# A four-layer Fourier operator on one core: sweeps, mixes and the last layer rearranged, with the field stored in halves

### Which function is being tuned?

```python
def _fourier_layer(v, W1, W2):
    x_ft = jnp.fft.rfft2(v)
    out1 = jnp.einsum('bixy,ioxy->boxy', x_ft[:, :, :M1, :M2], W1)
    out2 = jnp.einsum('bixy,ioxy->boxy', x_ft[:, :, -M1:, :M2], W2)
    out_ft = zeros; out_ft[:, :, :M1, :M2] = out1; out_ft[:, :, Sx - M1:, :M2] = out2
    return jnp.fft.irfft2(out_ft, s=(Sx, Sy))

v = transpose(concat([x, gx, gy], -1) @ p_w + p_b, (0, 3, 1, 2))      # 128 x 32 x 64 x 64
for i in range(4):
    v = _fourier_layer(v, W1[i], W2[i]) + einsum('bcxy,cd->bdxy', v, w_w[i]) + w_b[i]
    v = (v - mean(v, (0, 2, 3))) * rsqrt(var(v, (0, 2, 3)) + 1e-05) * bn_g[i] + bn_b[i]
    if i < 3: v = relu(v)
h = squeeze(einsum('bcxy,cu->bxyu', v, q_w) + q_b)                     # 128 x 64 x 64
h = concat([h, txt], axis=1)
h = h + attention(layernorm(h)); h = h + experts(layernorm(h))         # not touched by the change
```

### What does the change do?

The constants of the inverse transforms are laid out anew, so that the inverse in y multiplies two halves of 64 rows by 128 columns, and the inverse in x writes two halves of 64 rows. The transposes are merged into fewer instructions with contiguous outputs. The modes stay on the chip: GpSimd copies them into the next mix's operand. The sweep keeps three field buffers and another order of products; each group's field is stored in two halves, each behind its own half's eviction, in runs of 2 KB where they were 4 KB. Squares are written in place in PSUM. The last sweep becomes another phase: the final channel product and the projection are multiplied into one vector, so that the field is read once and summed over channels, and the spectral part is projected before its inverse transform. Core of the diff:

```diff
@@ shape_constants @@
-        inv[16 * j + 8:16 * j + 14] = sy[6 * j:6 * j + 6]
-    inv[8] = 0.0
-    idfty = np.kron(np.eye(4), inv)
+        inv[16 * j + 6:16 * j + 12] = sy[6 * j:6 * j + 6]
+    inv[6] = 0.0
+    idfty = np.tile(np.kron(np.eye(2), inv), (2, 1))
...
@@ inverse_x, turn_inverse, turn_spectrum @@
                 rows = slice(64 * j, 64 * j + 64)
-                out = ps[:, 2 * q + j, :].rearrange("p (c t k) -> p t c k", t=2, k=8)[:, t, :, 0:6]
-                ins = nc.tensor.matmul(out, K["idftx"][rows, t, h, :], yt[rows, 2 * q + h, :], start=(h == 0), stop=(h == 1),
-                                       skip_group_check=True)
+                ins = nc.tensor.matmul(ps[64 * h:64 * h + 64, 2 * q + j, 192 * t:192 * t + 192], K["idftx"][rows, t, :],
+                                       yt[rows, :, 2 * q + h, :], start=True, stop=True)
     return ins
 def turn_inverse(nc, st, ps, q):
-    return nc.vector.transpose(st[:, q].rearrange("p x c -> p c x"),
-                               ps[:, 2 * q:2 * q + 2, :].rearrange("p j (c m) -> p c j m", m=16))
+    return nc.vector.transpose(st[:, q].rearrange("p x c -> p c x"), ps[:, 2 * q:2 * q + 2, :].rearrange("p j (m c) -> p c j m", c=C))
 def turn_spectrum(nc, yt, ysb):
-    return nc.vector.transpose(yt[:, :, :].rearrange("p g (c k) -> p k g c", k=6), ysb)
...
@@ mix_phase: later mixes read K["xm"], which the sweep has filled @@
-            for p in range(NP):
-                if p >= 2:
-                    eng.wait_ge(s.xm_v, p - 1)
-                    eng.wait_ge(s.xm_a, p - 1)
-                if first:
+                for p in range(NP):
+                    if p >= 2:
+                        eng.wait_ge(s.xm_v, p - 1)
+                        eng.wait_ge(s.xm_a, p - 1)
                     for k in range(2):
                         for ri in range(2):
                             at = 64 * k + C * ri
...
-        raw = ctx.enter_context(nc.sbuf_tensor(f"m_raw{tag}", [P, 2, 2, PB, HALF], F32))
-        xm = ctx.enter_context(nc.sbuf_tensor(f"m_x{tag}", [P, 2, HALF, B], F32))
-        yo = ctx.enter_context(nc.sbuf_tensor(f"m_y{tag}", [P, 2, B, 32], F32))
-        yx = ctx.enter_context(nc.sbuf_tensor(f"m_yx{tag}", [P, 2, 2, CH], F32))
+        xm = K["xm"]
+        if first:
...
@@ sweep_phase @@
+        v = ctx.enter_context(nc.sbuf_tensor(f"p_v{tag}", [P, 3, PX], F32))
...
+            def load(i):
+                b = i % 3
+                if i >= 3:
+                    eng.wait_ge(u_out[b], 128 * (i // 3))
+                    eng.wait_ge(s.zq_done, 2 * (i - 2))
+                    eng.wait_ge(s.vt_ready, 4 * (i - 2))
...
+            def store(i):
+                b = i % 3
+                for half in range(2):
+                    eng.wait_ge(s.uo_ready, NCH * i + G * half + G)
+                    for a in range(4):
+                        rows, cols = slice(C * a, C * a + C), slice(CH * half, CH * half + CH)
+                        eng.dma_start(V[i].rearrange("(g c) (a m) -> a c g m", g=G, a=4)[a][:, :, cols],
+                                      v[rows, b].rearrange("p (g m) -> p g m", g=G)[:, :, cols]).then_inc(u_out[b], 16)
+            spectrum_in(0)
+            load(0)
+            load(1)
+            spectrum_in(1)
+            for i in range(n):
+                if i < 4:
                     load_weights(eng, s, K, fw, layer + 1, i)
+                if i + 2 < n:
+                    spectrum_in(i + 2)
+                    load(i + 2)
+                store(i)
...
+            for i in range(n):
+                pool.wait_ge(s.sp_ready, i + 1)
+                for j in range(2):
+                    for k in range(2):
+                        nc.gpsimd.tensor_copy(xm[64 * k:64 * k + 64, j, :, G * i:G * i + G].rearrange("p (x k) b -> p x k b", k=6),
+                                              sp[64 * j:64 * j + 64, :, :, 16 * k:16 * k + M1].rearrange("p g k x -> p x k g"))\
+                            .then_inc(s.xm_a, 1)
+                pool.wait_ge(s.xm_a, 4 * i + 4)
+                if i == 3:
+                    pool.wait_ge(s.w_in, 64)
+                if 3 <= i < 3 + PIECES:
+                    for piece in range(2 * (i - 3), 2 * (i - 3) + 2):
+                        turn_weights(pool, s.w_fix, K, piece)
...
+                    nc.scalar.activation(ps[:, e, a, :], ps[:, e, a, :], ACT.Square,
+                                         accum_out=K["zs"][:, at:at + 1]).then_inc(s.sq_done, 1)
...
+            for i in range(n):
+                e = i % 2
+                evict(i, e, 0)
+                evict(i, e, 1)
+                squares(i, 1 - e, 0)
+                squares(i, 1 - e, 1)
...
+            for i in range(n):
+                e = i % 2
+                if i >= 1:
+                    pixels_turn(i - 1, 1)
+                if i >= 2:
+                    modes_turn(i - 2, 1 - e)
+                if i + 1 < n:
+                    spectrum_turn(i + 1)
+                if i >= 1:
+                    rows_turn(i - 1, 1 - e)
+                pixels_turn(i, 0)
+                if i + 1 < n:
+                    inverse_turn(i + 1, e)
+            pixels_turn(n - 1, 1)
+            modes_turn(n - 2, 1)
+            rows_turn(n - 1, 1)
+            modes_turn(n - 1, 0)
...
+            def pixels(i, e, half):
+                b = i % 3
                 if half == 0:
+                    pe.wait_ge(u_in[b], 16 * loads * (i // 3 + 1))
+                for g in range(G):
+                    if half == 1:
+                        pe.wait_ge(s.uo_ready, NCH * i + g + 1)
+                    elif i >= 1:
+                        pe.wait_ge(s.sq_done, NCH * i - G + g + 1)
+                    if g == 0:
+                        pe.nop(nofuse=True)
+                    for a in range(4):
+                        rows, col = slice(C * g, C * g + depth), 1024 * a + CH * half
+                        nc.tensor.matmul(ps[C * a:C * a + C, e, g, :], weights[rows, C * g:C * g + C], v[rows, b, col:col + CH],
+                                         start=True, stop=False, skip_group_check=True)
+                for q in range(2):
+                    pe.wait_ge(s.t_ready, 2 * i + q + 1)
+                    for d in range(2):
+                        for b1 in range(2):
+                            for h in range(2):
+                                x = 16 * b1 + 4 * (2 * half + d)
+                                rows, col = slice(64 * h, 64 * h + 64), 256 * d + 128 * b1
+                                lines = st[rows, q, x:x + 4, :].rearrange("p a c -> p (a c)")
+                                ins = nc.tensor.matmul(ps[:, e, 2 * q + h, col:col + 128], lines, K["idfty"][rows, :],
+                                                       start=False, stop=True, skip_group_check=True)
+                                if d == 1 and b1 == 1:
+                                    ins.then_inc(s.um_done, 1)
+            def channels(i, e, half):
+                if half == 1:
+                    pe.wait_ge(s.uo_ready, NCH * i + NCH)
                 for a in range(4):
+                    if half == 1:
+                        pe.wait_ge(s.sq_done, NCH * i + a + 1)
+                    if a == 0:
+                        pe.nop(nofuse=True)
                     for g in range(G):
+                        rows, col = slice(C * a, C * a + C), 1024 * g + CH * half
+                        ins = nc.tensor.matmul(ps[C * g:C * g + C, e, a, :], K["wbd"][rows, 1, rows], v[rows, i % 3, col:col + CH],
                                                start=True, stop=True)
                 ins.then_inc(s.zq_done, 1)
...
+            spectrum(0, 1)
+            for i in range(n):
+                e = i % 2
+                pixels(i, e, 0)
+                if i >= 1:
+                    y_product(i - 1, 1 - e)
+                pixels(i, e, 1)
+                if i >= 1:
+                    pe.wait_ge(s.a2_ready, 2 * i)
+                channels(i, 1 - e, 0)
+                if i + 1 < n:
+                    spectrum(i + 1, e)
+                channels(i, 1 - e, 1)
+                if i >= 1:
+                    pe.wait_ge(s.t_ready, 2 * i + 4 if i + 1 < n else 2 * i + 2)
+                    x_product(i - 1, e)
+            y_product(n - 1, 1)
+            pe.wait_ge(s.sq_done, NCH * n)
+            x_product(n - 1, 0)
...
@@ last_phase (new, in place of the last field_phase) @@
+            for k in range(n):
+                if k >= NV:
+                    eng.wait_ge(s.px_done, (k - NV) // 2 + 1)
+                eng.dma_start(v[k % NV], V[order[k]]).then_inc(u_in[k % NV], 16)
+            hv = h_img.rearrange("n g (r a m) -> (n g) a r m", r=4, a=4)
+            for a in range(4):
+                eng.wait_ge(s.hq_ready, a + 1)
+                eng.wait_ge(s.hq_ready_v, a + 1)
+                eng.dma_start(hv[:, a], hb[:, 1024 * a:1024 * a + 1024].rearrange("p (r m) -> p r m", r=4)).then_inc(s.hq_out0, 16)
```

(92 more changed lines are left out.)

657 lines of the change are left out of this document (320 added, 337 removed).

### Where does the old version spend its time?

The page is one execution under the profiler, slowest core; times in us unless marked ns, Lnnn a source line. Parts: engine busy times, 40 slices in busy tenths (PEclk is TensorE's granted clock), DMA queues, the critical chain, the costliest instruction groups (busy, mean ns, idle before and its releaser), DMA issues. The chain is left out here.

```text
span 4267.0 us, 109552 instructions
## 1 busy us (share of the span) xinstructions
PE 3385.8 (79%) x46184; PEld 2037.4 (48%) x46184; DVE 2504.0 (59%) x3890; ACT 1884.1 (44%) x3797; POOL 482.7 (11%) x337
## 2 busy tenths in 40 slices
PE   0679999937999993699999649999446778379999
PEld 0256666614666661366666326666312666223333
DVE  4567777736777772677777443333242676545555
ACT  0435555543555553355555344444311011046665
POOL 0331000023300000340000030000001344000000
PEclk7799999968999996899999879999778777689999
DMA  4267676658877774688777545444300221166775
GB/s 132 108 164 174 155 164 155 148 178 266 276 252 256 250 232 141 234 275 262 246 262 247 156 193 192 169 171 179 70 30 25 66 65 46 23 111 121 119 120 97
DMA packets 396803, 696.58 MB, mean 163 GB/s; under 512 B 174481, under 2 KB 317521, under 8 KB 379665
## 3 DMA queue, kind: packets, MB, share of 16 engines
q1 hardware_dynamic: 389282, 686.29, 56.2%
q10 hardware_dynamic: 7088, 3.95, 0.5%
HBM read 397.80 MB, written 292.34 MB: 162 GB/s over the span
## 5 line engine op out<-in xcount | busy, mean ns | idle before, releaser
L807 ACT ACTIVATE p_v<-p_ps,k_scale_bias 128x512 f32<-128x512 f32 x1024 | 787.9, 779 | 897.8 <-PE p_ps L940 839.5
L940 PE MATMUL p_ps<-k_idfty,p_t 128*128 128x256 f32 x4096 | 953.1, 386 | 0.0
L940 PEld LDWEIGHTS p_ps<-k_idfty,p_t 128*128 128x128 f32 x4096 | 757.5, 190 | 308.2 <-issue 214.6
L672 DVE STREAM_TRANSPOSE p_t<-p_ps 128x1024 f32<-128x1024 f32 x256 | 473.3, 1919 | 415.3 <-PE p_ps L665 415.3
L252 DVE STREAM_TRANSPOSE p_vt<-p_v 128x512 f32<-128x512 f32 x768 | 542.7, 711 | 269.9 <-ACT p_v L807 264.2
L815 ACT ACTIVATE p_j<-p_ps 128x512 f32<-128x512 f32 x768 | 447.4, 597 | 140.5 <-PE p_ps L954 140.5
L1859 DVE TENSOR_TENSOR x_ht<-x_ht,x_mask 128x384 f32<-128x384 f32 x512 | 268.5, 556 | 247.5 <-ACT x_ht L1833 245.4
L665 PE MATMUL p_ps<-p_yt,k_idftx 64*128 64x192 f32 x4096 | 374.8, 333 | 21.9 <-issue 21.9
L665 PEld LDWEIGHTS p_ps<-p_yt,k_idftx 64*128 64x128 f32 x4096 | 337.5, 190 | 108.8 <-issue 108.8
L1833 ACT ACTIVATE x_ht<-x_ph,x_b 128x384 f32<-128x384 f32 x576 | 303.1, 577 | 195.5 <-PE x_ph L1880 195.5
L232 PE MATMUL p_ps<-p_vt,k_dfty 32*32 32x512 f32 x6144 | 228.5, 602 | 100.4 <-issue 100.4
(11 more groups left out here) (233 smaller groups left out, 3388.5 us busy)
## 6 DMA issues: line engine op xcount, KB each, us to landing
field<-p_v SPq DMA_DIRECT2D x384, 512.0 KB, 10.6
p_v<-field SPq DMA_DIRECT2D x96, 2048.0 KB
y_spectrum<-m_y SPq DMA_DIRECT2D x24, 2048.0 KB, 7.6
p_y<-y_spectrum SPq DMA_DIRECT2D x128, 384.0 KB, 4.2
x_mask<-expert_weights SPq DMA_DIRECT2D x32, 1536.0 KB, 13.9
x_spectrum<-p_sp SPq DMA_DIRECT2D x384, 72.0 KB
m_raw<-x_spectrum SPq DMA_DIRECT2D x24, 1152.0 KB
k_mixw<-in_L_tok_fw_dram SPq DMA_DIRECT2D x16, 1152.0 KB
```

The lines of the kernel that those rows point to most:

```text
L672: return nc.vector.transpose(st[:, q].rearrange("p x c -> p c x"), ps[:, 2 * q:2 * q + 2, :].rearrange("p j (c m) -> p c j m", m=16))
L807: nc.scalar.activation(v[:, b, at:at + CH], ps[:, half if last_layer else b % 2, g, :], ACT.Identity if last_layer else ACT.Relu, bias=bia ...
L940: ins = nc.tensor.matmul(ps[:, e, g, 256 * d:256 * d + 256], lines, K["idfty"][:, :], start=False, stop=True, skip_group_check=True)
```

### What were the times without the change?

| what | value |
|---|---|
| time, median of 3 runs | 4272.75 us (4268.0 to 4279.57) |
| span of the profiled execution | 4267.0 us |
| PE busy / DVE busy / ACT busy / POOL busy | 79% / 59% / 44% / 11% |
| starts of the four mixes (GpSimd clears their tile) | 102.81, 887.95, 1660.26, 2439.33 us |
| idle time of GpSimd before its first copy in the second mix | 36.53 us |
| 950 to 1600 us, most of a sweep: PE, DVE, ACT, POOL busy | 591.57, 472.70, 347.58, 72.47 us |
| the same stretch: granted clock, DMA share, rate | 0.98, 0.79, 255 GB/s |
| rate of the slices of 5 us, 1300 to 1500 us, in which the DMA engines are 90% busy or more | 269 to 415 GB/s, 363 in two |
| one turn of half the rows, DVE (L257, 1024 columns), 1300 to 1500 us | 1228 ns |
| the x product of one group (L243), from its timeline | 1.77 us |
| accumulator read behind each square | 207 ns; the square itself 597 ns |

### What happened to the run time?

The edit saved 16.0% of the run time.

The changed kernel takes 3594.86 us (median of 4 runs, 3577.56 to 3669.63) against 4271.24 us of the kernel before, run beside it: a ratio of 0.8403, 95% interval 0.8374 to 0.8433. Runs of one kernel differ by up to 2.6%: in the profiles of these kernels the first sweep, unedited, took from 534 to 606 us and the token part behind the last stage from 1223 to 1294, longer the lower their granted clock was, so the experiments are compared by the other two sweeps.

What follows compares the result with a forecast made beforehand. The prediction took TensorE to bound the middle and last sweeps before the change, and a VectorE ring of about 17 us a group after it. 4273 - 240 (sweeps) - 110 (mixes) - 250 (last sweep) = 3673 us, given as 3670, range 3540 to 3810.

Steps and rivals of the forecast that it cites:

- TensorE limits the sweeps, and halving two products frees it: Middle sweeps: TensorE idles only about 1 us of each 19.67 us group; after the change it needs about 15 us.
- a ring through VectorE's turns, about 17 us, closes the group: Middle sweeps: VectorE's row, pixel and inverse turns alternate with TensorE's x product, pixels and y product, about 17 us a group.
- that ring: Middle sweeps: ScalarE's eight evictions and eight squares, some 12.7 us a group, plus about 4 us waiting at bank handovers.
- 240 us from the sweeps: Three sweeps of 96 groups in all: 17.2 us a group, 2.5 us saved on each, 240 us together.
- 110 us from the mixes: Three later mixes no longer read the spectrum back, for which GpSimd waited 36.5 us before their first result: about 110 us saved.
- 250 us from the last stage: Last sweep: 492 us in all before, about 240 us with set-up after reading each group once, 250 us saved.
- the 240: Last sweep's forecast time in us, set-up included: at least 5.8 us a group by transfers, up to 7 at lower clock.
- The way to end slower, a transfer limit by 2 KB stores on three buffers: Sweeps: each reload waits for both stored halves; 24 us a group, about 4330 us total; chance of ending slower 0.02.

### Why was the prediction right?

The forecast was 3670 us with a range of 3540 to 3810; the kernel takes 3594.86 us instead of 4271.24, a ratio of 0.8403 (0.8374 to 0.8433). The main cause is that TensorE's inverse transforms in the three sweeps cost about half and the last sweep no longer computes the field: of 691 us between the two profiles, the three sweeps gave 229.5, the last stage 296.3, the three later mixes with their gaps 172.6 and the token part 3.9, less 11.1 at the start. The forecast's terms were 240, 250 and 110 us. That the kernel is 75 us faster than forecast comes from the last two, which were 46 and 63 us too small.

- *TensorE limits the sweeps, and halving two products frees it.* Right. The y inverse went from 3.72 to 2.06 us a half, the x inverse from 2.87 to 1.76 us. With the y inverse issued twice, 3.76 us of TensorE work a group, the second and third sweeps took 652 instead of 538 us, 3.6 us a group.
- *Not all of it arrives: a ring through VectorE's turns, about 17 us, closes the group.* The length was right, the ring was not. A group that nothing disturbs takes 16.41 us. With the inverse turns written packed, 1.4 us of VectorE time less a group, it still takes 16.41 us, and ScalarE's idle times in it stay 2.24, 2.54 and 1.18 us. With ScalarE's squares in pairs of banks it takes 15.87 us, and with both edits again 15.87. So the group is held by ScalarE and the PSUM banks that it hands to and fro with TensorE. The forecast had that ring too, as 12.7 us of work and about 4 of waiting, and set it aside as the shorter one. That the two are nearly equally long is why the time came out right: luck in the choice, not in the sum.
- *240 us from the sweeps.* 229.5. The undisturbed group, 16.41 us, was better than the 17.2 forecast, but about half of the groups are longer, and the mean is 17.1; the kernel before kept its mean (19.5) close to its usual group (19.39), and below the 19.67 of the one that was read. Errors of the two kinds cancelled. Most of the longer groups' excess, 42 us over the three sweeps, lies in the 23 of 90 that ran below full clock; in the kernel before there were none inside the sweeps. The forecast thought of a lower clock for the last stage alone.
- *110 us from the mixes.* This term was mis-sized: 172.6. The forecast priced only the reading back, by GpSimd's 36.5 us of waiting. With the modes' round trip through memory put back, each gap grew by 34 us, as forecast for it. The remaining 16 to 19 us of each gap lie at the sweep's end, where 37 to 39 us from the last eviction to the mix became 20 to 22. There the old order stored fields three groups late and spectra four groups late, VectorE waited 12.48 us for those stores, and TensorE's last products stood behind it. Since the round trip put back in the new order cost only about 1 us there, it is the order that saved them; no run put the old order back. And the last mix, which no longer stores its result, took 43.8 instead of 61.9 us.
- *250 us from the last stage.* Mis-sized as well: 296.3. Transfers at 363 GB/s would have given 186 us for the products, and the rest of the 240 was set-up. The set-up took 53 us, but the products 152.6: five of the 32 groups were loaded before they began, and the stretch moved 387 GB/s. Halving the loads cut the stretch from 152.6 to 108.6 us; cutting the products left it at 155.5. So transfers set it, as said.
- *The way to end slower, a transfer limit by 2 KB stores on three buffers.* It did not come. Storing both halves only after the whole group left the sweeps at 537 us, so there was slack. And 2 KB runs are not dearer: two such packets took 209 ns in the changed kernel, where one of 4 KB had taken 226 before.
- *What the store's form did bring* lay outside the forecast. One store of a group in four transfers of 512 KB made each sweep 31 us longer; eight transfers of 256 KB did not, with runs of 4 KB or of 2 KB, early or late. So some 1 us a group of the change's gain hangs on transfers of half the size, not on the early halves that name it. What grew is TensorE's idle time without a releaser in the profile: 34 waits over 0.6 us in two sweeps instead of 10, and 31 of the 34 ended 2.2 to 3.0 us after a packet of instructions had started on its own queue, where chance would give about six. That TensorE waited for instructions is thus close to shown; how a larger store holds them back is open.
- *The start* was taken as unchanged and cost 11 us: VectorE turns the first weights in 96 small instructions of 0.30 us instead of 48 of 0.45, and with the gaps between them that takes 35.0 instead of 23.5 us.

The measured total leaned on one thing outside the change: the first sweep took 534 us in one profile and 605 in another of the same kernel, with a mean granted clock of 0.95 and 0.83.

### What carries over to other kernels?

When an engine busy over 90% of the time is relieved, add up every ring that could close next through the handovers between engines. Where two come out within a microsecond, the sum does not tell which one holds: here 1.4 us taken off the wrong one left the group as it was, and 0.54 us came from the other. Read such an edit on the shortest group that repeats at full clock; the mean of a sweep also moves with the clock. Price a removed round trip by both its ends: what is read back, and what the old order still has to drain when the stage is over. Undo a redesign's most visible part in steps (time of issue, size of run, size of transfer) before crediting it: here only the last mattered.

### What did the runs show of the hardware that was not expected?

- The same 2 MB, stored in transfers of 512 KB, cost 0.9 us more a group than in transfers of 256 KB (569 against 539 us a sweep, both in 4 KB runs). In the kernel before, where TensorE was busy 91% of the time, stores of 256 KB in 2 KB runs gained 0.08 us a group over stores of 512 KB in 4 KB runs.
- With the 512 KB stores, 31 of TensorE's 34 waits over 0.6 us without a releaser ended 2.2 to 3.0 us after the start of a packet of instructions.
- Stores of 2 KB packets took 104 to 121 ns, of 4 KB 226 to 275 ns: no price for the shorter run.
- A stretch of reads alone reached 430 GB/s in a slice of the page and 387 in the mean. The Trainium skill (DMA: Bandwidth & Descriptors, Bandwidth) measures 425 GB/s for 16 MB on one core, which this agrees with. The sweeps, which also write and are not set by transfers, moved 275 GB/s in the mean.
- A transpose of 128x1024 from PSUM took 1917 ns with its output strided by 32 words, 1230 packed.
- The same first sweep ran at a mean granted clock from 0.83 to 0.95 in different executions, 605 and 534 us. Inside the sweeps, 23 of 90 groups of the changed kernel ran below full clock in one profile, and none of the kernel before, with TensorE busy 95% of the time in both (950 to 1400 us after, 1300 to 1500 us before). What lowers the clock was not found.
